# ScalarE's order of copies and layer norms in a linear-attention layer: q and k together, and one wait for each half of v

## The edit

On ScalarE, the two copies of k move from behind the two layer norms to directly behind the copies of q. On TensorE, the single wait in front of wo for both halves of v becomes one wait in front of each half of wo, for that half of v. Nothing else differs.

```diff
--- before.py
+++ after.py
@@ -199,12 +199,12 @@
                     if c == 0:
                         pe.wait_ge(s_w["wo"], 16)
                     pe.wait_ge(d_YT[c % 2], slot(c))
-                    if has(i):
-                        pe.wait_ge(a_v, 2 * (i + 1))
-                    else:
-                        pe.wait_ge(v_y, i - 1)
-                    proj_half(4, YT[c % 2], wo, 0, p_wo)
-                    proj_half(5, YT[c % 2], wo, 1, p_wo)
+                    for half in range(2):
+                        if has(i):
+                            pe.wait_ge(a_v, 2 * i + half + 1)
+                        else:
+                            pe.wait_ge(v_y, i - 1)
+                        proj_half(4 + half, YT[c % 2], wo, half, p_wo)
 
                 c = i - 3
                 if has(c):
@@ -440,6 +440,11 @@
                     for half in range(2):
                         ac.wait_ge(p_q, 2 * i + half + 1)
                         ac.copy(qk[:, half * 512:half * 512 + 512], bank(half)).then_inc(a_q, 1)
+                if has(i):
+                    for half in range(2):
+                        ac.wait_ge(p_k, 2 * i + half + 1)
+                        ac.copy(qk[:, D + half * 512:D + half * 512 + 512],
+                                bank(2 + half)).then_inc(a_k, 1)
                 c = i - 3
                 if has(c):
                     ac.wait_ge(v_nmr, i + 2)
@@ -455,10 +460,6 @@
                     ac.activation(ln1[c % 2][:], xs[c % XS][:], AF.Identity, bias=nmr[:, 0:1],
                                   scale=rstd[:, 0:1]).then_inc(a_ln1, 1)
                 if has(i):
-                    for half in range(2):
-                        ac.wait_ge(p_k, 2 * i + half + 1)
-                        ac.copy(qk[:, D + half * 512:D + half * 512 + 512],
-                                bank(2 + half)).then_inc(a_k, 1)
                     vv = vaug[i % 2][:].rearrange("p (h e) -> p h e", e=65)
                     if has(i - 2):
                         ac.wait_ge(p_kv, i - 1)
```

## What the kernel has to compute

```python
h = LN(x)
q, k, v = h @ Wq.T, h @ Wk.T, h @ Wv.T           # split in 16 heads
q, k = elu(rope(q)) + 1, elu(rope(k)) + 1
# causal linear attention, step by step
K_sum += k_t;  KV += outer(k_t, v_t)
y_t = (q_t @ KV) / max(q_t . K_sum, 1e-6)
x2 = x + y @ Wo.T
out = x2 + LN(x2) @ sign(W).T
```

## Baseline

| quantity | before |
|---|---|
| time, median of 3 runs | 757.82 us (757.66 to 758.16) |
| time of the profiled execution | 756.94 us |
| its span, slowest core | 755.3 us (all cores 752.7 to 755.3) |
| mean granted TensorE clock | 0.952 to 0.958 of full speed |
| TensorE busy (matmul) | 640.0 us, 85% |
| VectorE busy | 455.4 us, 60% |
| ScalarE busy | 339.4 us, 45% |

### One profiled run, no edit

How to read it: one execution, slowest core, us unless ns; L and a number is a source line. 1 busy time by engine, 2 the same in 40 slices (tenths; PEclk the granted TensorE clock), 3 DMA queues, 4 the chain that set the end, 5 groups by cost and what they waited for, 6 DMA issues and landing times.

```text
span 755.3 us, 13506 instructions; the slowest of 8 cores (752.7 to 755.3 us)
## 1 busy us (share of the span) xinstructions
PE 640.0 (85%) x4594; PEld 302.5 (40%) x4594; DVE 455.4 (60%) x682; ACT 339.4 (45%) x552; POOL 39.0 (5%) x73
## 2 busy tenths in 40 slices
PE   0166089999999999999999999999999999999653
PEld 0022044444444444444444444444444444444311
DVE  1021166666777776666666666677777666667530
ACT  1021745544444455555554554444445555554210
POOL 3000000000000000000000000000000000000000
PEclk9988579999999999999999999999999999999975
DMA  9999525675676755466565665466555455544321
GB/s 160 183 188 168 110 56 98 127 126 112 117 116 119 98 116 124 108 108 121 126 128 126 126 126 124 114 114 126 115 102 131 98 105 112 123 98 85 88 80 42
DMA packets 183874, 87.68 MB, mean 116 GB/s; under 512 B 170240, under 2 KB 170240, under 8 KB 183808
## 3 DMA queue, kind: packets, MB, share of 16 engines
q1 hardware_dynamic: 169392, 42.78, 35.6%
q0 software_dynamic: 14416, 44.04, 22.9%
HBM read 38.57 MB, written 16.78 MB: 73 GB/s over the span
## 4 chain that ended last, share of the span: by engine, by line
DVE 35%; issue 22%; PE 20%; ACT 10%; DMA 7%; another core or an unknown queue 3%; DVEq 1%; ACTq 1%; POOL 0%; SPq 0%; POOLq 0%
PE R L130 19%; DMA wv<-wvT 6%; DVE Asb L369 5%; DVE rot L354 4%; DVE qk L348 4%; DVE rot L342 4%; ACT qk L460 4%; DVE bn L300 3%; DVE outb L401 3%; DVE bn L307 3%; ACT lnA L455 3%; DVE ex L357 3%; DVE phi L391 1%; ACT lnB L448 1%
## 5 line engine op out<-in xcount | busy, mean ns | idle before, releaser
L130 PE MATMUL R<-wq,lnAT 128*128 128x512 bf16 x512 | 121.9, 393 | 46.9 <-DMA lnAT<-lnA 38.4
L130 PE MATMUL R<-wo,YT 128*128 128x512 bf16 x512 | 120.1, 389 | 15.9 <-ACT vaug L467 8.7
L130 PE MATMUL R<-wf,lnBT 128*128 128x512 bf16 x512 | 118.0, 384 | 8.3 <-DMA lnBT<-lnB 8.3
L342 DVE TENSOR_TENSOR rot<-qk,tabS_s 128x2048 bf16<-128x2048 bf16 x32 | 39.2, 1225 | 140.5 <-ACT qk L460 140.5
L130 PE MATMUL R<-wv,lnAT 128*128 128x512 bf16 x512 | 117.1, 382 | 6.5 <-DMA wv<-wvT 6.5
L130 PE MATMUL R<-wk,lnAT 128*128 128x512 bf16 x512 | 115.7, 379 | 0.0
L130 PEld LDWEIGHTS R<-wq,lnAT 128*128 128x128 bf16 x512 | 49.2, 100 | 108.1 <-issue 58.6
L428 ACT ACTIVATE lnv<-mv,epsc 128x2 f32<-128x2 f32 x36 | 10.7, 297 | 174.7 <-DVE mv L319 146.5
L479 ACT ACTIVATE ex<-ex 128x2048 bf16<-128x2048 bf16 x32 | 61.3, 1915 | 56.1 <-DVE ex L357 56.1
L130 PEld LDWEIGHTS R<-wo,YT 128*128 128x128 bf16 x512 | 48.9, 100 | 76.8 <-issue 26.6
L130 PEld LDWEIGHTS R<-wf,lnBT 128*128 128x128 bf16 x512 | 50.6, 99 | 70.6 <-issue 11.8
(11 more groups left out here) (48 smaller groups left out, 593.7 us busy)
## 6 DMA issues: line engine op xcount, KB each, us to landing
xs<-x POOLq DMA_DIRECT2D x32, 512.0 KB, 4.7
out<-outb POOLq DMA_DIRECT2D x32, 512.0 KB, 5.0
wq<-wqT POOLq DMA_DIRECT2D x1, 2048.0 KB, 21.4
wk<-wkT POOLq DMA_DIRECT2D x1, 2048.0 KB, 34.7
wv<-wvT POOLq DMA_DIRECT2D x1, 2048.0 KB, 46.8
wo<-woT POOLq DMA_DIRECT2D x1, 2048.0 KB, 60.6
wf<-wfT POOLq DMA_DIRECT2D x1, 2048.0 KB, 73.9
tabS_s<-tabS SPq DMA_DIRECT2D x1, 512.0 KB, 6.1
```

What stands on the lines that cost most here:

```text
L130: m = pe.matmul(bank(b), lhs[:, k, :], w[:, k * D + half * 512:k * D + half * 512 + 512], start=(k == 0), stop=(k == 7))
L342: ve.tensor_tensor(out=rot[:].rearrange("p (h x j) -> p h x j", x=2, j=32), in0=swapped, in1=tabS[:, i * 64:(i + 1) * 64].rearrange("p (x ...
```

## Timing with the edit

The edit saved 2.3% of the run time.

| quantity | before | after |
|---|---|---|
| median time of four runs | 757.78 us | 740.78 us |
| ratio to before, 95% interval | | 0.9771 (0.9751 to 0.979) |
| span of the profiled execution, slowest core | 755.3 us | 739.3 us |
| a steady round, from one start of wq to the next | 20.08 us, about every third 20.35 us | 19.53 us |
| TensorE busy between 500 and 600 us | 96.58 us | 99.44 us |

The kernel is 17.0 us faster, and the prediction had 16.6. One of the four runs of the kernel after took 796.92 us, with a lower granted clock on the cores of one die, and the ratio leaves it out. No engine has less to do: the busy times are what they were or a little more.

The account below looks back on a forecast made before the run. The prediction took TensorE to set the pace of the steady rounds, with two recurring waits: 8.7 + 7.9 = 16.6 us, so 757.8 - 16.6 = 741.2. Predicted time 741 us, range 736 to 750.

Parts of the forecast that it names:

- The sum: Steady rounds: TensorE's waits for v copies, 8.7 us, and for outb, 7.9 us, both go, saving 16.6 us.
- The first step: Steady rounds, about 20.1 us each: TensorE sets the pace, with only two waits coming back in nearly every round.
- The two terms: wo's wait for v copies (8.7 us, 30 times) and the next wq's for outb (7.9 us, 24 times), both removed.
- The lead of the rotation: On VectorE, with k copied ahead of the layer norms, the rotation starts about 2 us sooner.
- The danger named: Layer norms about 1.1 us later delay transposes; if TensorE waits in 30 rounds, 33 us lost; slower 0.05.

## Afterwards

### Why the prediction was right, and which step of it was not

The main cause: before the change, each steady round was set by a closed ring of VectorE and ScalarE of 20.08 us (20.35 us in about every third round), in which the two layer norms stood between the copies of q and the copies of k that release the next rotation. Moving k ahead of them takes 2.3 us of ScalarE's work out of this ring. The round falls to what TensorE needs, 19.53 us, which it reaches only because wo also no longer waits for the second half of v: with the new order alone a round took 19.86 us. The kernel went from 757.78 to 740.78 us.

- **The sum held.** The prediction took the two waits of TensorE that came in nearly every round, 8.7 us for the copies of v and 7.9 us for outb (VectorE's addition that frees wq's banks), as what the change removes: 16.6 us. It removed 17.0 us, and neither wait is left in the trace after. As TensorE was otherwise busy, the sum of its steady waits was just the distance from the old limit to the new one, and that is why the number was right. That the ring would fall below TensorE's own time, so that no new wait arose, the prediction did not work out; in this it was lucky.
- **The first step was wrong.** The prediction said that TensorE sets the pace in the steady rounds. It did not: with 8 of TensorE's matmuls a round left out, about 55 us in all (an estimate from 0.216 us each), the kernel before took 755.58 us against 758.25 us beside it, and its usual round stayed at 20.07 us; the same cut took the kernel after from 740.78 to 708.19 us. The chain of waits on the profile before hinted at it: 35% of it VectorE, 22% issue (an engine waiting for nothing that the profile shows), 10% ScalarE and only 20% TensorE. The prediction read TensorE's waits and passed over the chain.
- **The two terms were not independent.** The prediction gave each wait its own saving. With only TensorE's wait for v split in halves the kernel took 756.91 us, 1.3 us less than the kernel before beside it, where one wait's total would have given 749.1: the wait for v vanished (8.7 us) and came back in front of the attention output, for x2 (8.4 us), because the ring still took 20.08 us. With only ScalarE's new order it took 750.13 us, with 8.1 us of waiting for v. Only both together give 740.78. A prediction for the split alone, made by the same sum, would have been wrong by some 8 us.
- **The lead of the rotation was right.** The rotation was to start about 2 us sooner; it starts 7.9 us behind the start of wq instead of 10.4, and the second copy of k is now bound by k's own matmuls, for which it waits 0.43 us.
- **The danger named was none.** The layer norms were to start about 1.1 us later, with the transposes behind them, which could have cost 33 us; the first starts 0.8 us later, 7.64 us behind the start of wq instead of 6.87. Between 300 and 650 us TensorE waits for no transpose, and over the whole span these waits are 39.4 us for the layer norm of wq's input (before: 38.4) and 8.3 us for that of wf's (before: 8.3), three waits in all.

The Trainium skill, page "Perfetto Trace Analysis", section "Identifying the Most-Contended Engine", says to take the engine with the highest occupancy as the bottleneck and to optimize it first; it warns that for TensorE the busy share of matmuls is no good measure of its headroom, and that the busy share of its weight loads is one of two to use instead. Here TensorE had by far the highest busy share, 96.58 of 100 us in the steady rounds, with 45.84 us for its weight loads against VectorE's 69.58, and a lighter TensorE was worth 2.7 us: the measurement bears out the warning, and it decides against reading the limit off TensorE's matmul occupancy. The same page, section "Optimization Strategy", says to find the gaps on that engine and what blocks it there; the gaps were the right ones, as the trace after shows, but what one of them is worth did not follow from its length.

### What to carry to other kernels

In a pipeline of engines, look for the closed ring: follow the chain of waits from one operation to the same operation a round later, and see whose work fills the round. An engine that is busy 97% can still be waiting for such a ring, and taking away one of its waits then only moves the wait. Test a suspected ring by leaving out work of the busy engine: if the round stays, as here with half of one projection left out, that engine does not set it. Take work that the ring does not need (here the layer norms) out from between its links; only then do the waits of the busy engine count, and a change that is worth next to nothing alone (here 1.3 us) may be worth about 9 us on top.

### What was not expected of the hardware

TensorE's granted clock was 1.00 of full speed between 500 and 600 us both before and after, so the fuller TensorE (99.44 against 96.58 of 100 us) cost no clock there. ScalarE's delays of 0.27 to 0.30 us, in about every third round, were not expected; before the change they lengthened the round from 20.08 to 20.35 us, after it the same rounds took 19.53 us like the others, and what causes them the traces do not show.
